# A graph-attention layer: edge tiles that begin at each group of 128 nodes, and the own row's share kept from the scans

## What was changed

Edge tiles now begin anew at the first edge of each window. The kernel computes from the position of each window's first edge how many tiles (count / 128, rounded up) and visits (tiles / 3, rounded up, at least 2) it has; small matmuls place these numbers, and indirect DMAs fetch 128 consecutive edges of `src`, `dst` and `alpha` for each tile. This replaces the tile ranges computed in the set-up stage and the loads of laid-out `src` and `dst` columns. GpSimd gathers 836 tiles in place of 784. The share of the own row is written to memory after the scans and fetched with one indirect DMA for each window. The running sum of W, its folding and the `total` matmul are gone.

```diff
-EXPS, STEPS, SPOTS = 14, 21, 11
...
+VB = 7
+VISITED = -(-(E // P + NT + 2 * VT) // 2) * 2
+FREED = (VISITED - ROWS) // 2
...
+        "visit_edge": (np.arange(VB)[None, :] * P + np.arange(P)[:, None]) * float(P),
...
-        sp.wait_ge(ints, 18)
-        sp.dma_start(ranges_d, rout_i[:, 0:2]).then_inc(saved, 16)
+        sp.wait_ge(loaded, 160)
+        sp.dma_start(self_d[EP:EP + NP, :].rearrange("(p t) o -> p (t o)", p=P), C["ones_row"][:, 0:NT]).then_inc(saved, 16)
         sp.wait_ge(saved, 32)
-        sp.dma_start(ranges[:], ranges_d.rearrange("(o t) c -> o (t c)", o=1)).then_inc(r_loaded, 16)
-        sp.wait_ge(r_loaded, 16)
         sp.wait_ge(zero_out, 16)
...
+        runs = lambda flat: flat.rearrange("(e o) -> e o", o=1)
+
+        def fetch_runs(cols, flat, fetched):
+
+            for b in range(VB):
+                nc.gpsimd.indirect_dma_start(cols[:, b * P:(b + 1) * P], None, runs(flat), bass.IndirectOffsetOnAxis(ap=start_i[:, b:b + 1], axis=0)).then_inc(fetched, 16)
+
+        pool.wait_ge(started, 1)
+        fetch_runs(src_col, a["src"], src_in)
+        fetch_runs(dst_col[:].bitcast(I32), a["dst"], dst_in)
         pool.wait_ge(alpha_ready, 1)
         pool.dma_start(alpha_d.rearrange("(p c) -> p c", p=P), score[:]).then_inc(alpha_out, 16)
-        pool.wait_ge(alpha_out, 16)
-        pool.dma_start(tile_rows[:], alpha_d.rearrange("(b p e) -> p b e", p=BT, e=P)).then_inc(alpha_in, 16)
+        pool.dma_start(self_d[0:EP, :].rearrange("(p c) o -> p (c o)", p=P), own_score[:]).then_inc(alpha_out, 16)
+        pool.wait_ge(alpha_out, 32)
+        fetch_runs(w_col, alpha_d, alpha_in)
+        for t in range(NT):
+            nc.gpsimd.indirect_dma_start(self_all[:, t:t + 1], None, self_d, bass.IndirectOffsetOnAxis(ap=spot_i[:, t:t + 1], axis=0)).then_inc(self_in, 16)
+        pool.wait_ge(self_in, 16 * NT)
...
+        def turn_plan():
+
+            pe.wait_ge(planned, 1)
+            for k in range(3):
+                last = nc.tensor.matmul(turn_ps[0:NT, k:k + 1], plan[0:1, k, :], C["ones_row"][0:1, 0:1], start=True, stop=True)
+            last.then_inc(plan_turned, 1)
+
+        def place_runs():
+
+            pe.wait_ge(reached, VB)
+            for b in range(VB):
+                row = line_ps[0:1, b * P:(b + 1) * P] if b < 4 else turn_ps[0:1, (b - 3) * P:(b - 2) * P]
+                nc.tensor.matmul(turn_ps[:, b:b + 1], reach[0:NT, b, :], plan_cols[:, 1:2], start=True, stop=True)
+                last = nc.tensor.matmul(row, plan_cols[:, 2:3], reach[0:NT, b, :], start=True, stop=True)
+            last.then_inc(plan_turned, 1)
+
+        def turn_runs(rows, ready, n):
+
+            pe.wait_ge(ready, n)
+            for b in range(VB):
+                last = nc.tensor.transpose((line_ps if b < 4 else turn_ps)[:, b % 4 * P:(b % 4 + 1) * P], rows(b), C["ident"])
             last.then_inc(cols_done, 1)

...
+        crossing = {24: lambda: both_lookups(2 * LOOKED), 26: first_turns, 28: place_runs, 30: lambda: to_row(ends_of, 2),
+                    32: lambda: to_cols(1), 34: lambda: turn_runs(tile_run, cols_ints, 1), 36: lambda: to_row(ends_of, 3), 38: lambda: to_cols(2),
+                    40: targets_turned, 46: weights_turned}
...
+            V.tensor_tensor(own_score[:], own_score[:], fore[:], ALU.mult)
...
+        def plan_visits():
+
+            tiles_of, bodies = ways[:, 0, :], ways[:, 1, :]
+            then(V.tensor_tensor(tiles_of, pos[:, 1:NT + 1], pos[:, 0:NT], ALU.subtract))
+            then(V.tensor_scalar(count_i[:], tiles_of, 1.0 / P, (P - 0.5) / P - 0.5, ALU.mult, ALU.add))
+            then(V.tensor_scalar(tiles_of, count_i[:], 1.0, None, ALU.max))
+            then(V.tensor_scalar(count_i[:], tiles_of, 1.0 / VT, (VT - 0.5) / VT - 0.5, ALU.mult, ALU.add))
+            then(V.tensor_scalar(bodies, count_i[:], 2.0, None, ALU.max))
+            for k in (0, 1):
+                then(V.tensor_tensor_scan(befores[:, k, :], one, ways[:, k, :], 0.0, ALU.mult, ALU.add))
+            V.tensor_scalar(all_used[:], befores[:, 1, NT - 1:NT], float(VT), float(VT), ALU.mult, ALU.add)
+            then(V.memset(offsets[:], 0.0))
+            then(V.tensor_tensor(befores[:], befores[:], ways[:], ALU.subtract))
+            V.scalar_tensor_tensor(offsets[:, 0, 1:NT + 1], befores[:, 0, :], -float(P), pos[:, 0:NT], ALU.mult, ALU.add)
+            then(V.scalar_tensor_tensor(offsets[:, 1, 1:NT + 1], befores[:, 1, :], float(VT), befores[:, 0, :], ALU.mult, ALU.subtract))
...
+            V.tensor_tensor(plan[:, 1:3, :], offsets[:, :, 1:NT + 1], offsets[:, :, 0:NT], ALU.subtract).then_inc(planned, 1)
+
+        def reaches():
+
+            dve.wait_ge(plan_turned, 1)
+            V.tensor_copy(plan_cols[:], turn_ps[0:NT, 0:3]).then_inc(plan_kept, 1)
+            dve.wait_ge(plan_kept, 1)
+            for b in range(VB):
+                V.tensor_scalar(reach[0:NT, b, :], C["iota_row"][0:NT, :], plan_cols[:, 0:1], float(-b * P), ALU.subtract, ALU.is_ge).then_inc(reached, 1)
+
+        def starts():
+
+            dve.wait_ge(plan_turned, 2)
+            then(V.tensor_tensor(plan_starts, turn_ps[:, 0:VB], C["visit_edge"], ALU.add))
+            V.tensor_scalar(start_i[:], plan_starts, float(EP - P), None, ALU.min).then_inc(started, 1)
+            half = 2 * P
+            free_at = fore[0:1, 0:FREED]
+            V.scalar_tensor_tensor(free_at[:, 0:half], line_ps[0:1, 1:4 * P:2], float(1 + VT), C["freed"][0:1, 0:half], ALU.add, ALU.add)
+            then(V.scalar_tensor_tensor(free_at[:, half:FREED], turn_ps[0:1, P + 1:P + 2 * (FREED - half):2], float(1 + VT), C["freed"][0:1, half:FREED], ALU.add, ALU.add))
+            then(V.tensor_scalar(used_by[:], free_at, all_used[:, 0:1], None, ALU.min))
+
+        def convert(rows, ready, n):
+
+            dve.wait_ge(ready, 16 * VB)
+            dve.wait_ge(cols_kept, 2 * n)
+            V.tensor_copy(tile_rows.rearrange("p b e -> p (b e)"), rows).then_inc(cols_ints, 1)
+
+        def keep(cols, n):
+
+            dve.wait_ge(cols_done, n)
+            V.tensor_copy(cols[:, 0:4 * P], line_ps[:, 0:4 * P]).then_inc(cols_kept, 1)
+            V.tensor_copy(cols[:, 4 * P:VB * P], turn_ps[:, 0:(VB - 4) * P]).then_inc(cols_kept, 1)
+
...
+        between = {24: piece(flags, plan_visits), 26: piece(flags_row, spread_ends, reaches), 28: piece(starts, bent, tops),
+                   30: lambda: across(pen_row, -APART, ALU.add, ALU.max, 1),
+                   32: piece(lambda: carry(top, pen, ALU.add, ALU.max, 1), below_tops, lambda: convert(src_col[:], src_in, 0)),
+                   34: piece(lambda: keep(src_col, 1), lambda: convert(dst_col[:].bitcast(I32), dst_in, 1), totals),
+                   36: lambda: across(through_row, 0.0, ALU.mult, ALU.add, 2),
+                   38: piece(lambda: carry(score, same, ALU.mult, ALU.add, 2), all_weights), 39: shares,
+                   40: lambda: keep(dst_col, 2), 46: lambda: keep(w_col, 3)}
...
 def _(pool):
     free_at = []
-    for n in range(ET):
+    for n in range(VISITED):
         if n >= ROWS and n % 2 == 0:
             at_pair = (n - ROWS) // 2
             if at_pair % 8 == 0:
                 k = min(8, FREED - at_pair)
...
             hold(pool, row_used, free_at[at_pair % 8])
+        if n - ROWS >= E // P:
+            pool.wait_ge(row_in[n % ROWS], 16 * (n // ROWS))
         nc.gpsimd.indirect_dma_start(G[:, n % ROWS, :], None, h_rows, bass.IndirectOffsetOnAxis(ap=src_col[:, n:n + 1], axis=0)).then_inc(row_in[n % ROWS], 16)
...
-    def total(t):
-
-        pe.wait_ge(total_ready, t + 1)
-        pe.wait_ge(rs_step, t + 1)
-        nc.tensor.matmul(s_ps[:, 0:1], w_total[:], C["ones"], start=True, stop=True).then_inc(s_done, 1)
-
     def visit(v, at_tile, s, opens):

         for j in range(VT):
             row = pe.snap((at_tile + j) & (ROWS - 1))
             pe.wait_ge(landed, at_tile + (j + 1))
-            pe.wait_ge(w_ready, VT * v + j + 1)
+            pe.wait_ge(w_ready, VT * v + (j + 1 + VT))
             nc.tensor.matmul(acc_ps[s][:], W[:, j, :], G[:, ds(row, 1), :].rearrange("p o d -> p (o d)"), start=(opens and j == 0), stop=(j == VT - 1),
...
-        if back:
-            total(back[0])
-        if now:
-            t, s, i = now
             if not isinstance(t, int) or t < NT - 1:
...
-    def visit(v, at_tile, opens):
+    def visit(v, at_tile):

         for j in range(VT):
-            if j == 0:
-                hold(dve, summed, v + 1)
             dve.wait_ge(row_used, VT * v + j + 1)
             nc.vector.tensor_scalar(W[:, j, :], window[:], dst_col[:, ds(at_tile + j, 1)], w_col[:, ds(at_tile + j, 1)],
                                     ALU.is_equal, ALU.mult).then_inc(w_ready, 1)
-        hold(dve, w_ready, VT * v + VT)
-        if opens:
-            nc.vector.tensor_copy(w_sum[:], W[:]).then_inc(summed, 1)
-        else:
-            nc.vector.tensor_tensor(w_sum[:], w_sum[:], W[:], ALU.add).then_inc(summed, 1)
...
-                visit(v, tile_at(v), False)
```

(121 more changed lines are left out.)

63 lines of the change are left out of this document (20 added, 43 removed).

## The computation

```python
def gnn(x, src, dst, W, a_src, a_dst, bias):      # every node also has an edge to itself
    src, dst = concat([src, arange(n)]), concat([dst, arange(n)])
    h = x @ W.T
    e = leaky_relu((h @ a_src)[src] + (h @ a_dst)[dst], 0.2)
    e = exp(e - segment_max(e, dst)[dst])
    alpha = e / segment_sum(e, dst)[dst]
    out = segment_sum(alpha[:, None] * h[src], dst) + bias
    return x + elu(out)
...
xn = layernorm(x)
x = x + gnn(xn, ...) + mix(xn, ...)
x = x + ffn(layernorm(x), ...)      # top-2 of 8 experts
```

## Baseline

| what | value |
| --- | --- |
| median of 3 runs | 2686.04 us (2685.09 to 2690.85) |
| the profiled execution: time, span | 2681.16 us, 2679.4 us |
| busy: TensorE, VectorE, ScalarE, GpSimd | 91%, 61%, 34%, 48% of the span |
| scatter matmuls (L1159) | 1776 records, 839.0 us busy |
| gathers of h rows (L1056) | 784, 782.3 us busy |
| building W (L1257) | 888, 301.2 us busy |
| adding up W (L1263) | 247, 138.0 us busy |

### Its profile

The page is one execution under the profiler, slowest core; times in us unless marked ns, Lnnn a source line. Parts: engine busy times, 40 slices in busy tenths (PEclk is TensorE's granted clock), DMA queues, the critical chain, the costliest instruction groups (busy, mean ns, idle before and its releaser), DMA issues. The chain is left out here.

```text
span 2679.4 us, 53608 instructions
## 1 busy us (share of the span) xinstructions
PE 2445.0 (91%) x12032; PEld 1382.5 (52%) x12033; DVE 1625.1 (61%) x4117; ACT 902.6 (34%) x1583; POOL 1280.0 (48%) x1272
## 2 busy tenths in 40 slices
PE   3999899999999889999999999999999639999995
PEld 2555577766666422333444444444444426777773
DVE  2655466664222244566666666666667576889886
ACT  0333344442111100011122222323333426777774
POOL 1444520000000477777776666555555155777774
PEclk9999899999999999999999999999999759999998
DMA  4333633331001477777777776666666355777775
GB/s 177 128 128 123 97 110 102 101 103 35 24 24 32 130 208 215 212 223 223 245 245 219 218 218 204 199 211 195 198 194 203 136 200 104 131 130 132 132 130 83
DMA packets 178069, 409.96 MB, mean 153 GB/s; under 512 B 46749, under 2 KB 46781, under 8 KB 176930
## 3 DMA queue, kind: packets, MB, share of 16 engines
q0 software_dynamic: 90512, 280.63, 39.9%
q1 hardware_dynamic: 59074, 76.65, 10.2%
q10 hardware_dynamic: 28368, 51.41, 5.6%
HBM read 339.65 MB, written 68.82 MB: 152 GB/s over the span
## 5 line engine op out<-in xcount | busy, mean ns | idle before, releaser
L1056 POOL DMA_INDIRECT rows<-h_rows,src_col x784 | 782.3, 998 | 479.1 <-PE acc_ps L1159 230.0
L1159 PE MATMUL acc_ps<-rows,W 128*128 x1776 | 839.0, 610 | 58.8 <-DVE W L1257 32.1
L1159 PEld LDWEIGHTS acc_ps<-rows,W 128*128 128x128 f32 x1776 | 309.3, 189 | 528.1 <-issue 527.2
L1257 DVE TENSOR_SCALAR W<-window,dst_col,w_col 128x128 f32<-128x128 f32 x888 | 301.2, 373 | 314.2 <-PE acc_ps L1159 265.7
L1635 POOL DMA_INDIRECT out<-y,idx_add x105 | 167.4, 1594 | 113.3 <-issue 47.3
L649 POOL DMA_DIRECT2D alpha_d<-score x1 | 0.6, 573 | 461.7 <-DVE score L967 461.7
L1085 ACT ACTIVATE a_sd<-a_mv,cst 128x1 f32<-128x1 f32 x49 | 14.4, 295 | 602.6 <-DVE a_mv L1323 602.6
L1679 PE MATMUL o_ps<-w,hidT 128*128 x420 | 202.6, 605 | 7.4 <-DVE z L1739 3.0
L1669 PE MATMUL hid_ps<-xsT,w_now 128*128 128x128 f32 x1680 | 206.4, 276 | 0.2 <-issue 0.2
L1669 PEld LDWEIGHTS hid_ps<-xsT,w_now 128*128 128x128 f32 x1680 | 197.5, 193 | 1.1 <-issue 1.1
L773 PEld LDWEIGHTS q_ps<-hxnT,wqkv 128*128 128x128 f32 x1568 | 182.0, 193 | 12.0 <-issue 12.0
(11 more groups left out here) (303 smaller groups left out, 3461.1 us busy)
## 6 DMA issues: line engine op xcount, KB each, us to landing
lo_row<-src_lo SPq DMA_DIRECT2D x98, 256.0 KB, 3.2
xb<-in_x SPq DMA_DIRECT2D x49, 256.0 KB, 2.6
h_rows<-kb SPq DMA_DIRECT2D x49, 256.0 KB
fold_w<-in_x SPq DMA_DIRECT2D x49, 256.0 KB
rows<-h_rows,src_col POOLq DMA_INDIRECT x784, 3.8
a_own<-h_rows ACTq DMA_DIRECT2D x49, 256.0 KB, 4.0
a_xr<-in_x ACTq DMA_DIRECT2D x49, 256.0 KB, 5.3
out<-a_x ACTq DMA_DIRECT2D x49, 256.0 KB, 5.4
```

Of the source, the lines that this page charges most:

```text
L1056: nc.gpsimd.indirect_dma_start(G[:, n % ROWS, :], None, h_rows, bass.IndirectOffsetOnAxis(ap=src_col[:, n:n + 1], axis=0)).then_inc(row_in ...
L1159: nc.tensor.matmul(acc_ps[s][:], W[:, j, :], G[:, ds(row, 1), :].rearrange("p o d -> p (o d)"), start=(opens and j == 0), stop=(j == VT - ...
L1257: nc.vector.tensor_scalar(W[:, j, :], window[:], dst_col[:, ds(at_tile + j, 1)], w_col[:, ds(at_tile + j, 1)], ALU.is_equal, ALU.mult).the ...
```

## Forecast, written ahead of the run

It took GpSimd's gathers to bound the first window, TensorE the aggregation from 1100 us on and the middle stage; -28 - 15 - 25 + 5 + 4 - 10 + 8 = -61 gave 2625 us, 2595 to 2660 in 8 of 10 cases.

## On the chip

The kernel now needs 1.8% less time.

The changed kernel takes 2637.93 us (median of 8 runs, 2631.82 to 2641.21) against 2685.56 us for the kernel before (8 runs): a ratio of 0.9816, 95% interval 0.9804 to 0.9828, or 47.6 us less. The profiled executions have spans of 2633.2 and 2679.4 us.

What follows compares the result with a forecast made beforehand.

Steps and rivals of the forecast that it cites:

- The sums: Aggregation: without the `total` matmul TensorE saves about 15 us, and of its 29.7 us of waiting for W 25 go.
- The visits: Aggregation: 284 visits in place of 296, ten of them counting, save 28 us; extra gathers in the first windows cost 5.
- Set-up and middle: Before the aggregation: set-up 10 us shorter; middle stage about 8 us longer from transposes, placing matmuls and waits for VectorE.
- the unused last gathers may run some 4 us past the end: End of the aggregation: gathers of unused edge tiles run on past its end, costing some 4 us.
- The way to slower: Whole aggregation: gathers at 1.25 us set the pace, 52 more cost 65 us, giving 2749 us; slower had chance 0.04.

## Looking back

### Why the prediction was right, and which terms were off

**The outcome.** 2625 us was predicted, 2595 to 2660, faster; 2637.9 was measured, 12.9 above the likeliest value and inside the range. The main cause of the gain is the removal of VectorE's running sum of scatter matrices and of TensorE's `total` matmul behind it: 44.6 us. The kernel before with that part left out (the own row's share a constant), and its old edge tiles, took 2639.6 us against 2684.3, nearly all of the change's gain. The changed kernel with the sums put back as dead work took 2679.7 us, so the alignment, which is the edge tiles that begin at each window of 128 nodes, with its set-up, placing and extra gathers was worth 4.5 us. That the total came so near is in part luck: between the profiled spans the aggregation gained 7.4 us more than the terms for it say (70.4 against 63), while set-up and middle came out 5.1 us worse, the tail 16.2 and the expert part 0.9.

**The sums: right in kind, a little too small.** The prediction took 15 us for the `total` matmul and 25 for the waits of TensorE for W, 40 in all. Leaving the sums out shortened the time between first and last scatter matmul by 48.5 us, with old and with new tiles. With the old tiles, TensorE's wait for W fell from 32.1 to 5.9 us and 13.6 us of `total` matmuls went. From window 10 on the gain was 36.2 us, a little under the 40. What was missed lies in the first ten windows, where GpSimd's gathers set the pace and the prediction saw nothing to gain from a freer VectorE: 459.7 us became 447.8. With no sums beside them, gathers took 956 ns in place of 989 between 1045 and 1365 us; over 250 gathers that is 8 of the 11.9 us. The Trainium skill ("GPSIMD Engine Reference", 1. Specifications) says that GpSimd's interface to on-chip memory is shared with VectorE, with contention when VectorE runs certain modes or reads two inputs; the sum of scatter matrices reads two, and the shorter gathers agree, though no run here changed only the number of inputs.

**The visits: right in sum.** A visit is three scatter matmuls, and the estimate of 284 is what ran. 28 us gained, for ten visits, and 5 us lost to extra gathers in the first windows were predicted; compared with the kernel before without sums, the changed kernel gained 27.4 us from window 10 on and lost 5.5 us ahead of it, 21.9 net. The agreement is partly luck: from window 10 on the records show 161 visits in place of 172, so eleven fewer and not ten, and each gave 2.5 us and not 2.8.

**Set-up and middle: the saving was right, the price too small.** The set-up became 11.4 us shorter (10 predicted). The middle stage was to cost about 8 us; to the first scatter matmul 14.5 us were lost, so that it begins 3.1 us later than before. Of these, 10.7 us were lost ahead of the fold, a row of 16 matmuls at the end of the middle stage. 7.5 us went in one place: 14 matmuls that place the tiles hold TensorE for 5.47 us, the granted clock falls from 1.00 to 0.53 (half is 1.2 of 2.4 GHz) while they run, and the key matmuls behind them take 5.62 us and not 3.60. In all four kernels with these matmuls the clock was 0.60 to 0.74 from 657 to 663 us, and 1.00 in the two without them; which property of the matmuls does it was not tried. The other 3.8 us were lost from the fold on, where the clock was 0.72 against 1.00 from 886 to 892 us and the fold took 5.46 us against 3.84, and behind the fold, where it was 0.50 against 0.73 from 903 to 910 us. These are not shown to be the change's: the kernel before without the sums, whose code is the old one up to the aggregation, also had 0.72 and 0.50 there and a fold of 5.26 us, and the changed kernel with 28 gathers left out had 1.00 at the fold, which took 3.84 us. So about 11 of the 14.5 us are the change's, where 8 were predicted.

**The step that failed: "the unused last gathers may run some 4 us past the end".** The tail from the last scatter matmul to the next part grew from 31.0 to 51.2 us, by 20.2. The prediction gave no working for its 4 us and said nothing of what these gathers read. The 30 unused tiles all read the padding of the source list, which names row 0 throughout, so each gather reads one row 128 times. In 25 us of the tail 19 such gathers were issued and their queue moved the bytes of 13.5; they landed after 14.9 us, and the stores of the last windows landed after 13 us, so that ScalarE waited 10.67 and 10.52 us for its store buffer. With the padding naming different rows and the same number of gathers, they landed after 4.4 us, the tail was 34.8 us and the kernel took 2615.4 us; with 28 of the 30 unused gathers left out the tail was 30.9 us and the time 2610.3 us. So 16.4 us of the 20.2 came from the repeated row and 3.9 from the number of gathers. The predicted 4 us are about what unused gathers of different rows cost. The Trainium skill ("DMA: Bandwidth & Descriptors", Issuing engines are not separate DMA queues) says that DMAs of all issuing engines run on the same 16 DMA engines and interleave; the trace agrees, since stores issued by ScalarE, which land after 2.0 us in the tail of the kernel with 28 gathers left out, took 13.5 us beside GpSimd's.

**The way to slower** was that gathers 1.25 us apart would set the pace of the whole aggregation. They did so in the first ten windows, where the extra gathers cost 5.5 us, but not behind them: there 27.4 us were gained although more tiles are gathered, and GpSimd still waited 132.3 us for TensorE between 1365 and 2030 us.

### What to carry to other kernels

A running sum on an engine that is busy for 61% of the time can still cost time on the path, here 48.5 us: with it TensorE waited longer for W (32.1 us against 5.9), and the gathers of another engine were slower too. When work is padded to a fixed count, look at which addresses the padding names, and whether the padded transfers stand ahead of the last stores; spreading the padding over many rows gave back most of the cost. Sum a change by stretches between fixed events of the trace: a net gain of 46 us was here -70, +20 and a saving of 11 given back before it was used. And a difference of a few us in such a stretch is only the change's if a run of the same code shows it too: the clock at the fold differed between kernels with the same code there.

### What was not expected of the hardware

- 128 reads of one row of 2 KB in a gather are far slower than 128 reads of different rows: 14.9 against 4.4 us to landing, with a full DMA share moving 184 GB/s against 267 GB/s at a share of 0.85. Both are for gathers issued 1.25 us apart, so the 14.9 us hold the wait behind earlier gathers.
- Gathers issued by GpSimd are shorter when VectorE has no two-input sums beside them: 956 against 989 ns from 1045 to 1365 us, and 964 against 998 ns over the whole stage; with the sums put back into the changed kernel, 993 against 968 ns.
- The granted clock of TensorE fell to half within a row of small matmuls, although TensorE shows as busy throughout: 1.00 from 650 to 654 us, 0.53 from 654 to 657 us.
- At one place of unchanged code, the fold, the granted clock was 1.00 in two profiles and 0.72 to 0.77 in four (886 to 892 us), and its 16 matmuls took 3.84 us in the two and 5.26 to 5.47 us in the four.
